# A graph layer's attention stage: the weighting of a block's values moved from sixth to first in VectorE's step

## The diff under test

In VectorE's list for the second layer the stage `weight_values`, still with lag 17, moves from the sixth place to the first. Nothing else differs.

```diff
-            pipeline(dve, [(one_hot_t, 0), (products, 2), (rescale, 19), (add_agg, 19), (pair_parts, 2), (weight_values, 17), (local_maxima, 3),
+            pipeline(dve, [(weight_values, 17), (one_hot_t, 0), (products, 2), (rescale, 19), (add_agg, 19), (pair_parts, 2), (local_maxima, 3),
                            (running_maxima, 4), (segment_maxima, 5)], BLOCKS, KEEP, straight=True)
```

## What the kernel has to compute

```python
Q, K, V = (enh @ W + b).reshape(N, H, D)      # for Wq, Wk, Wv
mod_k = K[src] + 0.2 * rel[:, None, :]
scores = jnp.einsum('ehd,ehd->eh', Q[dst], mod_k) / D ** 0.5
seg_max = jax.ops.segment_max(scores, dst, num_segments=N)
ex = jnp.exp(scores - seg_max[dst])
denom = jax.ops.segment_sum(ex, dst, num_segments=N)
w = ex / denom[dst]
agg = jax.ops.segment_sum(w[:, :, None] * V[src], dst, num_segments=N)
```

## The kernel as it stood

| | us |
|---|---|
| median of 3 runs | 1915.42 |
| lowest, highest | 1903.12, 1918.43 |
| profiled execution, own time | 1911.21 |
| its span in the profile | 1908.9 |
| busy PE / VectorE / ScalarE / GpSimd | 1575.8 / 1497.1 / 1203.4 / 987.5 |

### Its profile

The page is one execution under the profiler, slowest core; times in us unless marked ns, Lnnn a source line. Parts: engine busy times, 40 slices in busy tenths (PEclk is TensorE's granted clock), DMA queues, the critical chain, the costliest instruction groups (busy, mean ns, idle before and its releaser), DMA issues. The chain is left out here.

```text
span 1908.9 us, 40302 instructions
## 1 busy us (share of the span) xinstructions
PE 1575.8 (83%) x10541; PEld 1412.4 (74%) x10541; DVE 1497.1 (78%) x3330; ACT 1203.4 (63%) x2883; POOL 987.5 (52%) x1072
## 2 busy tenths in 40 slices
PE   6979999999999999981947777787778887787874
PEld 3779999999999999960836666666667666676653
DVE  5569998999899998978736778777777776787876
ACT  1468887888788888824624555555555555555664
POOL 0456555555555555508454555555555554545416
PEclk7989999999999999995978899989998988989988
DMA  4466666666566666600276666666566665656632
GB/s 126 158 181 183 183 184 171 181 182 182 169 179 183 182 181 179 182 26 28 101 285 189 179 173 178 180 174 179 168 181 183 176 171 171 195 167 180 204 128 93
DMA packets 158121, 319.40 MB, mean 167 GB/s; under 512 B 29479, under 2 KB 96776, under 8 KB 157412
## 3 DMA queue, kind: packets, MB, share of 16 engines
q0 software_dynamic: 66560, 219.06, 40.9%
q1 hardware_dynamic: 91364, 98.01, 16.3%
HBM read 291.90 MB, written 25.06 MB: 166 GB/s over the span
## 5 line engine op out<-in xcount | busy, mean ns | idle before, releaser
L477 POOL DMA_INDIRECT gath<-edge_in_tab,idx x392 | 407.4, 1039 | 301.5 <-issue 182.3
L1181 PE MATMUL bank<-weighted,hot 128*128 128x260 f32 x880 | 254.4, 415 | 80.9 <-ACT hot L725 46.2
L490 POOL DMA_INDIRECT kept_more<-kv_tab,idx x176 | 177.4, 1008 | 168.6 <-PE bank L1181 55.7
L1181 PEld LDWEIGHTS bank<-weighted,hot 128*128 128x128 f32 x880 | 161.7, 203 | 110.7 <-ACT hot L725 57.1
L1181 PE MATMUL bank<-w_lo,relu_hi 128*128 128x256 f32 x784 | 222.0, 283 | 0.0
L1181 PE MATMUL bank<-w_hi,relu_lo 128*128 128x256 f32 x784 | 221.9, 283 | 0.0
L1181 PE MATMUL bank<-w_hi,relu_hi 128*128 128x256 f32 x784 | 221.3, 282 | 0.0
L490 POOL DMA_INDIRECT hs<-kv_tab,idx x132 | 135.9, 1030 | 110.5 <-PE bank L1181 52.1
L490 POOL DMA_INDIRECT xs<-kv_tab,idx x132 | 131.3, 994 | 99.6 <-DVE weighted L1089 45.1
L632 ACT ACTIVATE relu_hi<-bank 128x512 fp32r<-128x512 f32 x196 | 116.9, 596 | 99.8 <-PE bank L1181 79.9
L929 DVE TENSOR_TENSOR msg_lo<-msg,msg_hi 128x512 fp32r<-128x512 f32 x196 | 136.2, 695 | 39.5 <-ACT msg_hi L643 31.3
(11 more groups left out here) (270 smaller groups left out, 4959.1 us busy)
## 6 DMA issues: line engine op xcount, KB each, us to landing
block_row<-row_tab SPq DMA_DIRECT2D x440, 64.0 KB
ea_in<-in_ea SPq DMA_DIRECT2D x392, 64.0 KB
kv_tab<-qkv_row SPq DMA_DIRECT2D x26, 258.0 KB, 2.4
edge_in_tab<-node_row SPq DMA_DIRECT2D x26, 256.0 KB, 2.0
gath<-edge_in_tab,idx POOLq DMA_INDIRECT x392
xs<-in_x SPq DMA_DIRECT2D x1, 3328.0 KB, 15.2
rows_tab<-xs SPq DMA_DIRECT2D x1, 3328.0 KB, 11.1
rows_tab<-hs SPq DMA_DIRECT2D x1, 3328.0 KB
```

What stands on the lines that cost most here:

```text
L477: g.indirect_dma_start(gath[:, q, i, :], None, edge_in_tab, bass.IndirectOffsetOnAxis(ap=idx[:, half, q, i:i + 1], axis=0)).then_inc(gath_ ...
L490: g.indirect_dma_start(kept(u, 0, KVW)[:, i, :], None, kv_tab, bass.IndirectOffsetOnAxis(ap=idx1[:, half, u % BATCH, i:i + 1], axis=0)).th ...
L1181: return nc.tensor.matmul(out_, lhsT=lhs, rhs=rhs, start=start, stop=stop)
```

## Forecast, written ahead of the run

The prediction took no one engine as the bound in the second layer's steady stage. It added 13 us for the wait for a free buffer and 0 for the gathers, giving 1926 us, range 1893 to 1958.

## Timing with the edit

About level: a run takes 0.32% more time than it did.

The changed kernel takes 1916.51 us (median of 34 runs) against 1910.97 us of the kernel before on the same chip (34 runs): ratio 1.0032, 95% interval 1.0020 to 1.0044. That is 6 us more, small but clear of zero. The profiled execution has a span of 1913.2 us against 1908.9.

A forecast was written before the change was run, and what follows sets the result against it.

The forecast's parts named there:

- The 13 us it added: Second layer, two-step rounds: 2.6 us per step against 2.27 between weightings; some 0.1 us charged in about 130 of 220 steps.
- The mechanism of the cost: VectorE's weighting, now first, waits for the aggregate two blocks back, which the add to agg needs two operations later.
- one stretch of two unhurried steps: Second layer from 1400.43 us: weighting to pair sum's end 2.36 us, TensorE head sum to aggregate's end 2.63.
- The handover that the prediction put at 0.1 us: Between VectorE and TensorE, two per round of two steps, an estimated 0.1 us each.
- the gain, set at zero: Second layer: weighted values come a step earlier, neighbours kept, but PE shows no wait for them; no gain counted.
- the gathers, which the prediction counted as nothing: Gathers may start a step earlier; off the path as long as PE does not wait for one, so 0 us.
- The strongest way to the other side: Gathers arrive late; the head start removes 20 to 30 us of unknown-source waits, near 1890 us; over 1% faster 0.20.
- GpSimd's waits for the weighting: GpSimd's waits in the second layer, 55.2 us for the first kind of slot alone, would shrink; counted as 0.

## Review

### Why the prediction was wrong in its terms and came near in sum

**The main cause.** The new order is worth 1.5%, and the wait for a free buffer of weighted values takes 1.8% back; the 0.3% that was measured (ratio 1.0032, 1.0020 to 1.0044) is what is left. With a third buffer, so that the weighting waits for the aggregate three blocks back in place of two, the changed order took 0.9854 of the time before (0.9827 to 0.9882; 28 us less). The same third buffer in the old order changed nothing (0.9988, 0.9964 to 1.0013). So the wait costs the changed order 1.0032 - 0.9854 = 1.8%, about 34 us. The two ratios come from two comparisons, whose kernel before took 1910.97 and 1916.35 us; the difference holds as far as a ratio carries from one to the other.

The forecast was 1926 us, the measured median 1916.51 against 1910.97 before. The 13 us it added make 1924 on the profiled execution of 1911.21 and 1928 on the median of 1915.42 that was known then. That the sum came near was luck: a cost some 21 us too small and a gain of 28 us left out nearly cancelled.

**The mechanism of the cost was right, its size was not.** The prediction said that two buffers make the weighting wait for an aggregate that VectorE earlier needed only two operations later, and charged 0.1 us in about 130 steps, 13 us. The trace after shows 85 waits of 2.0 us on average ahead of the weighting, 167.8 us of idle time where there was none, and the third buffer takes it to 0.3 us. That the waits are for the buffer the trace shows too: it holds the times of the semaphores' updates, and in 73 of the 85 the weighting begins 0.09 us after an update of the semaphore by which the aggregate reports its end. Not all of the idle time is new: ahead of the products and the add to agg VectorE had stood idle 165.5 us before, and 4.5 after. The estimate took one stretch of two unhurried steps, where the aggregate's row ends 0.4 us after the weighting would start, for all steps. There the row was right, the semaphore being updated at 1400.87, 0.01 us after the row's end; in the changed kernel's 73 waits the update came 2.1 us after the row's end in the median and more than 0.5 us after it in 64. The handover that the prediction put at 0.1 us was right (0.09). The Trainium skill, page "Perfetto Trace Analysis", section "Optimization Strategy", says that the same gap repeating on the engine that should be saturated can mean that there is no room for the next tile, by buffer count or tile size. The trace agrees: 167.8 us ahead of the weighting with two buffers, 0.3 with three.

**The step that failed outright is the gain, set at zero.** The prediction said that weighting first with lag 17 keeps its neighbours, being only a step younger. That holds in seven of ten steps. In the three with batch work the weighting moves from ahead of that work to behind it, and this was left out of the sum. With three buffers the two places can be compared at the same age of the block, on one chip and without the wait: ahead of the batch work 1.0017 (0.9987 to 1.0047), behind it 0.9854. With the younger block the place is worth 1.6%, 31 us, nearly all of it idle time of VectorE in the second layer. Why is not shown. With the weighting ahead, the trace has VectorE waiting after the row ends of a batch, 1.78 and 0.83 us in the batch looked at, where with it behind it has work. The chain from a batch's first scan to its last subtraction is 1.75 us shorter then, 9.91 against 11.66; but over the other kernels a shorter chain does not go with a shorter time.

**Neither part works alone.** With the weighting behind the batch work but at the old age of its block (first place, lag 18) the kernel took 1.0077 of the time before (1.0053 to 1.0102). With the younger block but still ahead of the batch work (sixth place, lag 16, two buffers) it took 1.0333 (1.0296 to 1.0369); with a third buffer, in another comparison, 1.0017. In the old order, the wait moved to the head of the step by itself cost 0.24% (0.9998 to 1.0050), which is not clear of nothing. That kernel has 126.6 us of idle time at the wait and 0.4 ahead of the products, where the kernel before had 123.2; so idle time at a wait is not yet its cost. That the wait is dear only where it holds up work that would otherwise run is a reading of this; no run isolates it. What the first-place, lag-18 kernel pays for is open: its trace shows TensorE waiting more for ScalarE's one-hot (69.4 us against 43.7 before), and no run isolates that.

**No run shows a gain from the gathers, which the prediction counted as nothing.** The strongest way to the other side was that gathers would start a step earlier and save 20 to 30 us. The kernel that weights a step younger in sixth place with three buffers frees the slots by the same rule as the fast one and is no faster than before (1.0017). That GpSimd's waits for the weighting would shrink was wrong: from 1060 to 1820 us they grew from 126.0 to 219.9 us over the three kinds of slot (86.9 + 75.4 + 57.6 after). GpSimd's idle time ahead of gathers stayed, 340.9 us before and 346.0 after; only the release named for it changed.

**What stays open.** It is open why the weighting's place among the batch work is worth 31 us with the younger block, and costs 0.8% with the old one. Whether the ratios carry from chip to chip is not shown either (the kernel before took 1886.28 to 1916.35 us): the changed order with two buffers was not timed beside the one with three. And it is open where the 6 us of the medians lie: in the one pair of traces the second layer is 3.2 us shorter after the change, and the time ahead of it, of the same instructions, 7.5 us longer.

### What to carry to other kernels

Rotating an in-order engine's list of stages is a change of lag only where every step holds the same work; where some steps hold more, write out the order of those steps and cost the new neighbours there. Before judging a new order, look at the waits that it brings to the head of the step: here a wait for the second of two buffers hid a gain of 1.5%, and a third buffer, worth nothing to the old order, let it out. When idle time leaves one place and comes up in another with the same sum, the trace alone does not tell gain from loss; take away the new wait and time it.

### What was not expected of the hardware

TensorE's clock after a pause was not told by the length of the pause alone. In the changed kernel it stood idle 2.05 us; the granted clock was then 0.50 from 1412 to 1414 us, the 1.2 GHz level, and the two matmuls of the head sum took 1.22 us against 0.59 at full clock:

```profile
1410.00:1412.00 2.00, 0.00 (x0) 0.00 (x0) 2.00 (x7) 1.73 (x5) 0.79 (x1) 0.98 0.30 103
1412.00:1414.00 2.00, 1.96 (x8) 1.67 (x8) 1.90 (x11) 0.00 (x0) 1.11 (x2) 0.50 0.63 145
...
1412.04 1.22 PE L1181 MATMUL bank<-xs,adder 128*128 128x256 f32 x2 [2.05 <-DVE xs L1025]
```

In the kernel before, a pause of 3.06 us at about the same point was followed by 0.70 us for the same two matmuls, with the granted clock at 1.00:

```profile
1409.45 0.70 PE L1181 MATMUL bank<-xs,adder 128*128 128x256 f32 x2 [3.06 <-DVE xs L1025]
```

And the end of a TensorE row is not always the time at which the work behind it is released. The aggregate's row above ends at 1401.17, its semaphore is updated at 1402.06, and the weighting that waits for it begins at 1402.15: 0.89 us to the update, 0.09 from there. Of the 73 waits whose update is recorded, eight had it within 0.1 us of the row's end, one a little later, and 64 more than 0.5 us after it, up to 3.6. The Trainium skill, page "Perfetto Trace Analysis", section "Summary: the profiler window per engine type", says that TensorE's end is an estimate and that the passing on of a semaphore is not shown. The trace agrees with the first: the update comes late by a varying time, the start after it by a steady 0.09 us.
